# First loads of a decoder layer in smaller pieces: x in two parts, Q/K/V weights by halves of the heads, a new set of schedule times, and 32 constant products at the start

**Trace summary.** How to read it: one execution, slowest core, us unless ns; L and a number is a source line. 1 busy time by engine, 2 the same in 40 slices (tenths; PEclk the granted TensorE clock), 3 DMA queues, 4 the chain that set the end, 5 groups by cost and what they waited for, 6 DMA issues and landing times.

```text
span 770.1 us, 24178 instructions
## 1 busy us (share of the span) xinstructions
PE 724.1 (94%) x9544; PEld 505.5 (66%) x9544; DVE 535.9 (70%) x1513; ACT 435.6 (57%) x880; POOL 272.6 (35%) x320
## 2 busy tenths in 40 slices
PE   5989999999999999999999999999869998999994
PEld 2547766766676676667767765677757786786553
DVE  8487756369647686875577589448889647863787
ACT  4877876254766544566664454753037765774341
POOL 6322112011232110544311137230175356547873
PEclk9999999999999999999999999999999999999998
DMA  8436567314000000420200032045295325422652
GB/s 278 150 89 193 162 145 194 100 49 141 3 3 2 3 2 8 161 81 3 71 2 2 2 116 106 3 162 171 87 336 181 102 83 168 146 101 76 241 189 84
DMA packets 55182, 80.78 MB, mean 105 GB/s; under 512 B 12577, under 2 KB 43425, under 8 KB 54561
## 3 DMA queue, kind: packets, MB, share of 16 engines
q1 hardware_dynamic: 48416, 62.71, 26.7%
q0 software_dynamic: 5376, 15.47, 5.2%
q10 hardware_dynamic: 1280, 1.05, 0.5%
HBM read 42.65 MB, written 33.41 MB: 99 GB/s over the span
## 4 chain that ended last, share of the span: by engine, by line
PE 70%; DVE 24%; issue 2%; ACT 1%; DMA 1%; POOL 1%; ACTq 0%; SPq 0%; DVEq 0%
PE ps L1682 30%; PE ps L1690 16%; PE ps L1781 7%; DVE xmax L1526 4%; PE ps L1907 3%; PE ps L1797 3%; PE ps L1762 3%; PE ps L1825 2%; DVE rows L1352 2%; DVE st L1331 2%; PE ps L1798 1%; DVE attn_mem L1492 1%; DVE qk L1488 1%; PE ps L1707 1%; DMA yT<-wv 1%
## 5 line engine op out<-in xcount | busy, mean ns | idle before, releaser
L971 POOL TENSOR_TENSOR qk<-square,qk 128x512 f16<-128x512 f32 x64 | 75.9, 1188 | 250.4 <-ACT qk L1063 250.2
L1682 PE MATMUL ps<-x_split,w_qkv 128*128 128x512 f16 x384 | 94.0, 382 | 0.9 <-DVE qk L1488 0.8
L1690 PE MATMUL ps<-attn_mem 128*64 128x65 f32 x1920 | 93.3, 226 | 1.0 <-issue 1.0
L1690 PEld LDWEIGHTS ps<-attn_mem 128*64 128x64 f32 x1920 | 78.3, 138 | 23.8 <-issue 22.0
L993 POOL DMA_INDIRECT rows_out<-attn_mem,dest x64 | 62.5, 976 | 43.6 <-ACT attn_mem L1164 28.8
L986 POOL DMA_INDIRECT rows_in<-rows,slot_i x48 | 46.6, 971 | 76.1 <-DVE slot_i L1425 63.0
L1488 DVE SCALAR_TENSOR_TENSOR qk<-ps,qk 128x512 f16<-128x512 f32 x64 | 43.8, 684 | 39.6 <-ACT square L1060 39.5
L1104 ACT ACTIVATE prob<-ps 128x512 f32<-128x512 f32 x96 | 54.2, 600 | 28.0 <-PE ps L1907 14.6
L1066 ACT ACTIVATE attn_mem<-ps 128x512 f32<-128x512 f32 x64 | 37.1, 595 | 53.2 <-PE ps L1762 53.0
L1057 ACT ACTIVATE qk<-ps 128x512 f16<-128x512 f32 x64 | 38.4, 601 | 45.1 <-PE ps L1682 39.2
L1682 PEld LDWEIGHTS ps<-x_split,w_qkv 128*128 128x128 f16 x384 | 37.1, 98 | 35.8 <-issue 2.5
(11 more groups left out here) (310 smaller groups left out, 1867.5 us busy)
## 6 DMA issues: line engine op xcount, KB each, us to landing
attn_mem<-rows_in SPq DMA_DIRECT2D x64, 144.0 KB, 2.8
late_mem<-ffn_w SPq DMA_DIRECT2D x17, 384.0 KB, 4.1
rows_in<-zero_row SPq DMA_DIRECT2D x32, 144.0 KB, 4.1
up_split<-late_mem SPq DMA_DIRECT2D x16, 256.0 KB, 2.8
x_stage<-xT SPq DMA_DIRECT2D x4, 512.0 KB, 5.0
down_split<-late_mem SPq DMA_DIRECT2D x16, 128.0 KB, 3.6
rows<-x SPq DMA_DIRECT2D x4, 512.0 KB, 4.7
xq<-late_mem SPq DMA_DIRECT2D x32, 64.0 KB
```

The lines of the kernel that those rows point to most:

```text
L971: pool.tensor_tensor(parts[:, 3, :], square[:, n % 2, :], parts[:, 2, :], ALU.subtract).then_inc(p_sql.sem, 1)
L1682: ins = pe.matmul(dst, lhs(i), rhs(j), start=first and n == 0, stop=last and n == 2)
L1690: ins = pe.matmul(dst[at:at + COLS, :], lhs[:, at:at + COLS], rhs, start=start, stop=stop)
```

**Starting point.**

| what | value |
|---|---|
| time, median of 3 runs | 773.03 us (772.47 to 773.7) |
| the profiled execution's own time, and its span | 771.85 us, 770.1 us |
| TensorE busy | 724.1 us (94%) |
| VectorE busy | 535.9 us (70%) |
| ScalarE busy | 435.6 us (57%) |
| GpSimd busy | 272.6 us (35%) |
| chain that ended last, by engine | PE 70%, DVE 24%, issue 2%, ACT, DMA and POOL 1% each |

**Computes.**

```python
def heads(W):
    return (x @ W).reshape(Bb, Tt, H, HD).transpose(0, 2, 1, 3)
q, k, v = (heads(Wq), heads(Wk), heads(Wv))
qp = _favor_plus(q, W_feat)              # exp(q @ W - |q|^2 / 2) / sqrt(128)
kp = _favor_plus(k, W_feat)
y = _causal_linear_attention(qp, kp, v)  # a scan over the tokens, head by head
y = y.transpose(0, 2, 1, 3).reshape(Bb, Tt, H * HD)
return y @ Wo
...                                      # then layer norms, a differential cross-attention, and 16 experts, 4 per token
```

**Patch.** Each piece of Wv, Wq and Wk is now 128 rows by 512 columns (eight heads), 256 KB, the first heads' six pieces ahead of the last heads' six; x of the first block comes as two parts of 256 KB, each with a load and a signal of its own, in turn with the first two pieces of Wv. ScalarE makes the high part of these x parts, VectorE the low part. The splits of the last heads' weights, their values and the context are no longer at the start but jobs with times in the table. VectorE's first memset is that of the constant `neg_half`, TensorE multiplies it by itself 32 times (128x128 by 128x128, result unused), and only two PSUM banks are cleared. The memset and select of `xk` on GpSimd go in two halves as jobs of the table. All tables of times are replaced by new values.

```diff
-    for n in (*range(0, 2 * NT, 2), *range(1, 2 * NT, 2)):
+    for n in range(0, 2 * NT, 2):
         put(-9, "values", 0, n)
     put(-9, "project", 0, 0)
     put(-9, "project", 0, 1)
-    put(-9, "context", 0, 0)
+    for c in range(NT):
+        put(MISC["values"] + c * MISC["values_d"], "values", 0, 2 * c + 1)
+    for i in range(6):
+        put(MISC["split"] + i * MISC["split_d"], "split", 0, 7 + i)
+    put(MISC["context"], "context", 0, 0)
...
-            sp.dma_start(x_stage[:, :, :], xT[:, :, 0:TB]).then_inc(xs_loaded.sem, 16)
-            for n in range(FEAT_PIECE + 1):
+            for k in range(KD):
+                sp.dma_start(x_stage[:, k, :], xT[:, k, 0:TB]).then_inc(xs_first[k].sem, 16)
+                load_piece(k)
+            for n in range(KD, QKV_PIECES + 1):
                 load_piece(n)
...
-            for n in range(4):
+            for k in range(KD):
+                act.wait_ge(*xs_first[k](0, 1))
+                act.activation(x_split[:, 0, 0, k, :], x_stage[:, k, :], ACT.Copy).then_inc(x0_high.sem, 1)
+                split_piece(k)
+            for n in range(KD, FEAT_PIECE):
                 split_piece(n)
-            for n, (half, c) in enumerate(itertools.product(range(2), range(NT))):
-                keep_values(0, 2 * c + half)
-                if n + 4 <= QKV_PIECES:
-                    split_piece(n + 4)
+            for c in range(NT):
+                keep_values(0, 2 * c)
+            split_piece(FEAT_PIECE)
...
-            dve.memset(xv[:, :, :, :], 0.0).then_inc(zeros_v.sem, 1)
-            dve.memset(w_feat_low[:, :, :], 0.0).then_inc(zeros_v.sem, 1)
-            dve.memset(neg_half[:, :], -0.5).then_inc(v_ones.sem, 1)
-            for bank in banks[0:FIRST_BANKS]:
-                dve.memset(bank[:, :], 0.0).then_inc(banks_clear.sem, 1)
+            dve.memset(neg_half[:, :], -0.5).then_inc(v_ones.sem, 1)
+            dve.memset(w_feat_low[:, :, :], 0.0).then_inc(zeros_v.sem, 1)
+            for bank in (KEY_BANK, VALUE_BANK):
+                dve.memset(banks[bank][:, :], 0.0).then_inc(banks_clear.sem, 1)
+            dve.memset(xv[:, :, :, :], 0.0).then_inc(zeros_v.sem, 1)
...
-            split_x(0)
-            for n in range(2):
-                split_low(n)
-            for bank in banks[FIRST_BANKS:]:
-                dve.memset(bank[:, :], 0.0).then_inc(banks_clear.sem, 1)
-            for n in range(2, QKV_PIECES):
+            for k in range(KD):
+                dve.wait_ge(*x0_high(0, k + 1))
+                dve.tensor_tensor(x_split[:, 0, 1, k, :], x_stage[:, k, :], x_split[:, 0, 0, k, :], ALU.subtract
+                                  ).then_inc(x0_low.sem, 1)
+                split_low(k)
+            for n in range(KD, FEAT_PIECE):
                 split_low(n)
...
-            pe.wait_ge(*banks_clear(0, FIRST_BANKS))
-            pe.wait_ge(*x_high(0, 1))
+            pe.wait_ge(*v_ones(0, 1))
+            for _ in range(WARM):
+                pe.matmul(banks[KEY_BANK - 1][:, 0:NF], neg_half[:, :], neg_half[:, :], start=True, stop=True)
             for k in range(KD):
+                pe.wait_ge(*x0_high(0, k + 1))
                 pe.wait_ge(*w_high(0, k + 1))
...
-            pe.wait_ge(*banks_clear(0, len(banks)))
+            pe.wait_ge(*banks_clear(0, 2))
```

A few of the new times, in units of one head:

```diff
-MISC = dict(keys=6.832, tail=8.292, setup=0.909, setup_d=1.015, load_x=1.404, split_x=-3.754, load_stream=11.123,
-            experts_0=-7.69, experts_1=-5.301, rows_in=-1.611, up=1.751, down=4.284)
+MISC = dict(values=3.155, values_d=0.244, split=0.282, split_d=0.376, context=1.713, keys=2.827, tail=10.896,
+            setup=2.472, setup_d=0.969, load_x=-1.721, split_x=-3.376, load_stream=15.291, experts_0=-7.656,
+            experts_1=-5.12, rows_in=-5.137, up=1.841, down=4.096)
```

More of the change, by code:

```diff
@@ L88 @@
 COLS = 64
+PIECE = 512
+WARM = 32
 UP, DOWN = 2, 4
@@ L94, in weighs @@
     return [("weigh", b, m) for g in range(NG) if last_chunk == GC * g + GC - 1 for m in (2 * g, 2 * g + 1)]
[L99 to L117, removed]
@@ L119 @@
-MISC = dict(keys=6.832, tail=8.292, setup=0.909, setup_d=1.015, load_x=1.404, split_x=-3.754, load_stream=11.123,
-            experts_0=-7.69, experts_1=-5.301, rows_in=-1.611, up=1.751, down=4.284)
+ATT = dict(project=(-2.33, -1.562), turn_keys=(2.048, 2.108), q_features=0.938, k_features=0.953,
+           attend=(1.746, 3.725), state=(2.68, 3.713), output=(3.722, 4.674), turn_output=5.522, values_0=1.13,
+           values_1=1.242)
+CHAIN = dict(first=3.362, first_d=0.447, out=4.027, out_d=0.005, norm1=4.362, turn=5.175, queries=5.603, scores=6.46,
+             scores_d=0.075, maxima=9.565, probs=9.964, probs_d=0.116, norm2=13.854, cross=15.238, gate=15.972,
+             route0=15.327, up=17.101, route1=16.21, route2=18.638, down=17.842, route3=19.073, prefix=21.923,
+             dispatch=22.098, keep=34.007, ends=22.961, dispatch_d=0.246)
@@ new lines @@
+CHAIN_2 = dict(first=3.376, first_d=0.372, out=3.963, out_d=0.001, norm1=4.523, turn=5.109, queries=6.022,
+               scores=6.957, scores_d=0.081, maxima=9.694, probs=10.182, probs_d=0.117, norm2=13.687, cross=15.291,
+               gate=16.94, route0=16.986, up=18.303, route1=17.409, route2=18.797, down=18.774, route3=20.617,
+               prefix=21.281, dispatch=13.972, keep=19.85, ends=22.784, dispatch_d=0.398)
+HOLD = dict(values=0.509, project=0.781, turn_keys=0.378, q_features=0.388, state=0.543, attend=0.605,
+            turn_output=0.714, k_features=0.614, output=0.557, project_out=0.626, turn_stream=0.868, queries=0.432,
+            scores=0.575, turn_maxima=0.392, probs=0.5, weigh=0.835, turn_cross=0.867, gate=0.204, shared_up=1.777,
+            shared_down=3.067, prefix=0.394, pack=1.081, weights=1.184, tile_turn=1.126, tile_up=1.123,
+            tile_down=1.281, dense_gate=1.135, dense_up=2.721, dense_weigh=1.554)
@@ L220, in chain_jobs @@
             put(start + at["ends"], "table", 0, 1)
[L224 to L228, removed]
+END = dict(first=-5.938, first_d=1.199, out=-2.67, out_d=0.293, norm1=-0.721, turn=0.323, queries=0.504,
+           scores=-0.138, scores_d=0.255, maxima=8.805, probs=9.931, probs_d=0.192, norm2=15.883, cross=19.064,
+           gate=19.46, route0=19.978, up=20.751, route1=21.621, route2=23.541, down=24.194, route3=25.435,
+           weights=26.832, dense=26.63, dense_d=2.135, dense_2=1.318, pick=1.122, keep=2.047, sum=6.524, sums=36.859,
+           sums_d=1.137, sums_n=0.526, early=-3.394, early_d=1.016, late=5.716, late_d=1.036, pack=0.384)
 def tile_time(k):
@@ L322 @@
 LATER = dict(
[L323 to L339, removed]
+    sync=dict(rows_in=0.558, setup=-0.205, load_x=6.278, load_stream=1.622, load_context=-1.559, queries=-1.565,
+              queries_last=3.19, keep=0.567, experts=-0.938, ends=2.696, fetch=-1.767),
@@ new lines @@
+    gpsimd=dict(project=1.009, weigh=0.872, dispatch=0.292, tile_down=-3.069, combine=-1.912, dense_keep=-0.189,
+                weigh_last=-4.411, setup=0.402),
+    scalar=dict(setup=-0.184, project=0.217, turn_keys=0.023, q_features=-0.047, k_features=0.14, values=0.067,
+                turn_output=0.009, turn_stream=-0.434, queries=-0.008, probs=0.092, turn_cross=-0.327, gate=-0.399,
+                shared_up=0.322, tile_turn=-0.351, tile_up=-0.368, tile_keep=0.366, tile_down=-0.387,
+                dense_gate=-0.704, dense_keep=-1.194, turn_stream_last=-2.12, queries_last=-0.972, probs_last=-0.99,
+                turn_cross_last=-1.13, gate_last=-0.135, shared_up_last=-0.262, split=-0.017, context=-1.254),
@@ new lines @@
+    vector=dict(setup=-0.145, project=0.098, attend=-0.102, state=-0.129, output=0.048, turn_output=-0.04,
+                project_out=-0.194, norm1=-0.453, turn_stream=-0.064, queries=-0.037, scores=-0.108,
+                turn_maxima=-0.15, weigh=-0.099, norm2=0.568, turn_cross=0.039, route=0.425, shared_up=-0.327,
+                shared_down=1.519, prefix=-0.191, tile_turn=0.164, tile_up=0.236, tile_keep=1.221, dense_up=0.701,
+                dense_weigh=0.31, dense_keep=1.956, split_x=-1.54, table=0.539, ends=-0.212, project_out_last=-0.791,
+                norm1_last=-1.251, scores_last=-0.169, weigh_last=-0.102, norm2_last=2.18, route_last=0.131,
+                turn_cross_last=-0.153, turn_stream_last=-1.722, queries_last=-0.257, turn_maxima_last=-0.809,
+                shared_up_last=0.29, shared_down_last=0.51, split=-0.367, context=1.472),
@@ L610, in decoder_layer @@
         yt_done = signal("yt_done", PAIRS)
-        xs_loaded = signal("xs_loaded", 1, 16)
-        x_high = signal("x_high"); x_low = signal("x_low")
+        xs_first = [signal(f"xs_first{k}", 1, 16) for k in range(KD)]
+        xs_loaded = xs_first[KD - 1]
+        x0_high = signal("x_high"); x0_low = signal("x_low")
+        x_high, x_low = x0_high.after(KD - 1, 1), x0_low.after(KD - 1, 1)
         v_kept = signal("v_kept", 2 * NT)
@@ L660, in decoder_layer @@
```

(98 more changed lines are left out.)

**Outcome.** Run time went down by 1.2%.

| kernel | time, median | ratio to before, 95% interval |
|---|---|---|
| before | 773.37 us (771.37 to 777.13, 10 runs) | |
| after | 764.17 us (761.41 to 768.06, 10 runs) | 0.9881, 0.9858 to 0.9903 |

The kernel became 1.2% faster, 9.2 us. The profiled execution of after took 768.01 us (span 766.3 us), near the top of its range, so its trace shows less than the median gain.

What follows compares the result with a forecast made beforehand. The prediction took TensorE, busy for 94% of the span, as the bound, so its standing time is what can be won. Terms of 1.8 + 1 + 2, about 5 us, gave 768 us, range 761 to 774.5 us.

Steps and rivals of the forecast that it cites:

- The early first product: At the start: smaller first loads and copies bring TensorE's first product from 9.08 to near 7.3 us, 1.8 us won.
- the landing times at 6.62 and 7.88: At the start: 1.26 us between landings for 512 KB, used to estimate the smaller loads at about 6.0 and 6.6 us.
- The constant products: At the start: 32 products in TensorE's idle time may take over the slow stretch, up to 1.5 us, summed as 1.
- The moved work "wins nothing by itself": Second half of the values, some 5 us, and context, 3.6 us, leave the start; doing them later itself gains nothing.
- VectorE's setup moving away: From 41 to 50 us: setup leaves busy VectorE; with the heads' chain beginning earlier and the y wait, 2 us.
- The new times counted at nothing: Whole program reordered; TensorE's free time at 520 to 600 us and the end may move a few us; counted nothing.
- The way to a slower time: Last block's chain delayed, free stretches at 520 to 600 us and end outgrow the start's gain: 777 us; slower 0.17.

**Why the prediction was right in direction and too small in size.**

The prediction was faster, 768 us, with 5 us gained; measured were 764.17 us and 9.2 us. The time lies in the range of 761 to 774.5.

The main cause of the outcome: TensorE stands less in the first 60 us. Without work on data it was 13.6 us there before and 6.2 after, 7.4 us less, and 6.3 us of that are still there at the last of the 64 projections, at 501 us. It takes two parts of the change together. With the small loads but the last heads' splits, values and the context kept at the start, the kernel took 777.6 us, more than before. With that work deferred but the old 512 KB loads, it took 770.6. With both, 764.2, and 765.6 with the constant products left out, so that some 5 us of the gain are the small loads', once the work is deferred. The new times with the old start gave 774.3 (ratio 1.0007, 0.9987 to 1.0028).

Point by point:

- **The early first product: right mechanism, half the size.** The prediction put it at 7.3 us, 1.8 us won; it began at 5.46 instead of 9.08, 3.6 won. The step that failed is "from the landing times at 6.62 and 7.88, which lie 1.26 us apart for 512 KB", by which half a first load saves 0.6 us: that is the spacing of loads that already flow side by side, and not the time in which the first one comes. The first load's 512 KB had taken 5.8 us from issue to landing in the profile; the two 256 KB parts took 2.9 and 3.6 us. The traffic shows why. When the old x landed, at 6.6 us, the queue had moved 1.11 MB, twice its bytes: the loads behind it shared the way. And it moved nothing up to 2.2 us, 184 GB/s from there to 4.8 us, and 380 to 8 us, so the first bytes are the dear ones. The two copies of ScalarE, put at 0.55 us each, took 0.63.
- **The constant products: counted at 1 us, not shown.** With them the 24 first products took 7.40 us, against 6.90 before. Without them the kernel took 765.6 us (ratio 0.9891, 0.9865 to 0.9918), which overlaps with the changed kernel (0.9858 to 0.9903). They may still help in part of the executions: of four profiled kernels with the constant products, two did the 24 products in 5.47 and 5.57 us, and of four without them none in less than 6.90.
- **The moved work "wins nothing by itself": this sentence was the wrong one.** What is moved is worth what stands where it goes. At the start this work lay ahead of the heads' chain, and later TensorE waited for VectorE (4.5 us between 33 and 50 us). Put later, the same products run in those waits: in the changed kernel 24 of them lie between 31.5 and 41.0 us, and the standing from 33 to 50 us is 0.62 us. The deferral alone, with the old loads, cut the standing from 33 to 60 us from 4.39 to 0.62 us, and the time by 3.7 us. The prediction gave this 2 us and put it down to VectorE's setup moving away; the new times alone moved that setup, and the standing stayed (4.39 us). By the ratios the worth of the deferral alone is 2.4 us, with intervals that overlap a little; that the standing goes with it is seen in all eight profiled kernels, 0.6 us in the four that defer this work and 4.4 to 4.5 in the four that do not. The small loads need the deferral: they bring the last heads' weights last, ScalarE converts them only behind the first heads' values or projections, and with the work kept early TensorE waited 4.3 and 4.9 us for their split (777.6 and 776.8 us).
- **A gain that was not counted: the clock behind the wait.** Behind its standing TensorE had 0.84 of the granted clock over 10 us before (50 to 60 us), and 1.00 after: 0.16 x 10 = 1.6 us, in these two executions. The clock does not fall after each such standing: with the new times and the old start TensorE stood 4.39 us between 33 and 60 us, in three waits of 2.3, 1.0 and 1.0 us, and the granted clock was 1.00 there and up to 100 us; with the work put back ahead of the projections the same three waits came, and it was 0.83 from 50 to 60 us. So how much of this every execution gains is not shown.
- **The new times counted at nothing: close.** With the old start they gave nothing; with the new start the old times took 766.5 us and the new ones 764.2, and the intervals of the two ratios (0.9904 to 0.9951 and 0.9858 to 0.9903) all but touch. The share of the new times is 2.3 us by the medians and 3.6 by the ratios, if there is one; why it should need this start stays open.

The sum by the traces: 3.5 us from the earlier first product (9.00 to 1.87 us standing in the first 9 us, less 3.59 us of constants), 3.9 from 33 to 50 us, 1.6 from the clock, less 0.5 for the slower 24 products, 8.5 us up to 60 us, in one execution each. The span of the profiled execution of after is only 3.8 us shorter, as it gave part back: from 60 us on TensorE stood 34.9 us, before 32.4, and its granted clock was lower late (0.91 against 0.96 from 640 to 680 us, 0.89 against 0.93 in the last window), by my estimate from these figures 3.6 us. That would leave 2.4 us of the 8.5 where 3.8 were measured, so the sum is good to a us or two. The lead was still 7.0 us at the 13th expert's high part (744.9 to 737.9 us) and 3.8 at the last one; between them TensorE waited 2.7 us for ScalarE, which stood behind an output norm's statistics. How often the end does that was not tried, so that 8.5 lies near the median gain of 9.2 does not prove each term.

The way to a slower time that the prediction named (the new order delays the last block) did not come: TensorE stands 11.3 us from 520 to 600 us, 11.6 before, and at the end 2.1 us longer (13.2 against 11.1), less than the start won.

**What to carry to other kernels.**

Where an engine that is busy for 94% of the span still has waits for another engine early on, look for work that is done ahead of the chain but needed late, and place it in those waits: here it fell into 4 us of waits there, while ahead of the chain it cost its own time and the later wait stayed. Smaller first loads shortened the way to the first product by more than the spacing of the later landings tells, since the first bytes came slowest; but put the loads in the order of need, and reorder the consumers with them, or a consumer in the old order will wait for what now comes and is converted last. To size a reordering, compare the bottleneck's standing time stretch by stretch; here that put the times of eight kernels in order, but for neighbours.

**What was not expected of the hardware.**

- The same start ran at two paces. In the profile of the changed kernel the weight loads of the first real products lie 0.43 us apart from 5.43 until 9.68 us (512 columns in 0.43 us are the 1.2 GHz level), although 32 constant products had run from 1.13 to 4.72 us. With the same first loads and constant products, two other kernels (the old times elsewhere; the deferred work put back ahead of the projections) ran them at full pace at once (5.47 and 5.57 us for the 24), and a third (that work right behind the first two projections) slowly until 9.26. The granted clock of the first 9 us says 1.00 in all four, so the pace has to be read from the spacing. The Trainium skill, "TensorE: Matmul & The Clock Gate", section "What's actually happening", says that the number of slow matmuls at the start varies from run to run for the same kernel; that could be so here too, as these four kernels, one execution each, had about 10, about 9 and in two cases none, but no kernel was profiled twice.
- A wait of the bottleneck can cost more than its length. In the run that had the last heads' splits, values and the context right behind the first two projections, TensorE stood 4.86 us for a split, and the 24 products after it took 6.65 us, where the same 24 took 5.34 us (15.81 to 21.15) in the kernel before, which had not stood; the granted clock of that stretch (20 to 33 us) was 0.89. Not every wait does this: with the old start and the new times TensorE stood 4.39 us in three shorter waits, and it stayed at 1.00.
